# Group norm and attention on one core: both halves' scores ahead of the last values, and other first loads

**Trace summary.** How to read it: one execution, slowest core, us unless ns; L and a number is a source line. 1 busy time by engine, 2 the same in 40 slices (tenths; PEclk the granted TensorE clock), 3 DMA queues, 4 the chain that set the end, 5 groups by cost and what they waited for, 6 DMA issues and landing times.

```text
span 2150.0 us, 28201 instructions
## 1 busy us (share of the span) xinstructions
PE 2130.5 (99%) x9445; PEld 1765.0 (82%) x9445; DVE 1439.2 (67%) x2289; ACT 673.8 (31%) x1118; POOL 797.9 (37%) x470
## 2 busy tenths in 40 slices
PE   7999999999999999999999999999999999999999
PEld 5888888888888888888888888888888888888887
DVE  5875675847668476784757758567674767847555
ACT  3241322414233132331423324132341423314231
POOL 1244343433433334332343434334443343423431
PEclk9999999999999999999999999999999999999999
DMA  7003021130302203021030210302112030210201
GB/s 171 20 24 94 1 74 44 34 83 0 97 20 56 61 5 103 10 62 55 13 104 0 63 54 24 93 0 79 38 52 65 0 99 18 59 59 10 68 1 60
DMA packets 109259, 106.03 MB, mean 49 GB/s; under 512 B 8492, under 2 KB 74032, under 8 KB 109232
## 3 DMA queue, kind: packets, MB, share of 16 engines
q1 hardware_dynamic: 107504, 102.53, 16.9%
q10 hardware_dynamic: 1728, 3.15, 0.6%
HBM read 72.10 MB, written 33.55 MB: 49 GB/s over the span
## 4 chain that ended last, share of the span: by engine, by line
PE 98%; DVE 1%; DMA 1%; SPq 0%; issue 0%; POOL 0%; ACT 0%; DVEq 0%
PE psum L866 22%; PE psum L868 22%; PE psum L867 22%; PE psum L953 11%; PE psum L954 11%; PE psum L955 11%; DMA w_k<-in_L_conv_wk_dram 1%; DVE products L721 0%; DVE xn_lo L553 0%; PE psum L885 0%; PE psum L912 0%; DVE x_t L726 0%; DVE row L621 0%; DVE t_lo L633 0%; DVE m_lo L553 0%
## 5 line engine op out<-in xcount | busy, mean ns | idle before, releaser
L866 PE MATMUL psum<-t_hi,xn_hi 128*128 128x512 f32 x1024 | 399.8, 390 | 0.5 <-DVE v_lo L553 0.5
L868 PE MATMUL psum<-t_hi,xn_lo 128*128 128x512 f32 x1024 | 398.5, 389 | 0.0
L867 PE MATMUL psum<-t_lo,xn_hi 128*128 128x512 f32 x1024 | 398.4, 389 | 0.0
L953 PE MATMUL psum<-v_hi,pt_hi 128*128 128x512 f32 x992 | 385.9, 389 | 0.0
L954 PE MATMUL psum<-v_lo,pt_hi 128*128 128x512 f32 x992 | 385.9, 389 | 0.0
L955 PE MATMUL psum<-v_hi,pt_lo 128*128 128x512 f32 x992 | 385.9, 389 | 0.0
L341 POOL TENSOR_TENSOR x_res<-x_res,out_bias 128x512 f32<-128x512 f32 (+1 forms) x144 | 180.0, 1259 | 434.1 <-issue 232.1
L648 DVE TENSOR_TENSOR top_part<-top_part,score 128x512 f32<-128x512 f32 x192 | 168.5, 878 | 235.9 <-ACT score L463 234.3
L463 ACT ACTIVATE score<-psum 128x512 f32<-128x512 f32 x256 | 151.3, 599 | 467.3 <-PE psum L868 467.3
L363 POOL TENSOR_TENSOR total_part<-total_part,score 128x512 f32<-128x512 f32 x186 | 270.8, 1456 | 46.6 <-ACT score L468 32.6
L468 ACT ACTIVATE score<-score 128x512 f32<-128x512 f32 x256 | 157.5, 633 | 295.6 <-DVE score L664 295.6
(11 more groups left out here) (120 smaller groups left out, 3046.9 us busy)
## 6 DMA issues: line engine op xcount, KB each, us to landing
x_res<-in_x_dram SPq DMA_DIRECT2D x128, 256.0 KB, 2.8
out_dram<-x_res SPq DMA_DIRECT2D x128, 256.0 KB, 2.0
x_blk<-in_x_dram SPq DMA_DIRECT2D x240, 128.0 KB, 3.0
score<-in_x_dram SPq DMA_DIRECT2D x16, 128.0 KB, 8.7
w_v<-in_L_conv_wv_dram ACTq DMA_DIRECT2D x4, 256.0 KB, 13.3
w_p<-in_L_conv_wp_dram ACTq DMA_DIRECT2D x1, 1024.0 KB, 18.3
w_q<-in_L_conv_wq_dram ACTq DMA_DIRECT2D x2, 256.0 KB, 4.8
w_k<-in_L_conv_wk_dram ACTq DMA_DIRECT2D x2, 256.0 KB, 7.9
```

Of the source, the lines that this page charges most:

```text
L866: nc.tensor.matmul(dst, s_hi_, m_hi_, start=n == 0, stop=False)
L867: nc.tensor.matmul(dst, s_hi_, m_lo_, start=False, stop=False)
L868: last = nc.tensor.matmul(dst, s_lo_, m_hi_, start=False, stop=n == len(pairs) - 1)
L953: nc.tensor.matmul(dst, hi[:, m, queries], v_hi[:, m, :], start=m == 0, stop=False)
```

**Old kernel.**

- median of 3 runs: 2151.51 us (2150.71 to 2151.59)
- profiled execution, its own time: 2151.72 us
- its span: 2150.0 us
- TensorE busy: 2130.5 us, 99%, 9445 instructions
- VectorE busy: 1439.2 us, 67%
- ScalarE busy: 673.8 us, 31%
- GpSimd busy: 797.9 us, 37%
- granted TensorE clock, 0:20 us and 20:40 us: 1.00, 1.00
- DMA, 0:20 us and 20:40 us: 207 and 252 GB/s

**Task.**

```python
def _L0_conv_ref(x, gamma, beta, wq, bq, wk, bk, wv, bv, wp, bp):   # x: (16, 32, 32, 512) float32
    xn = group_norm(x, gamma, beta)          # 32 groups, EPS = 0.001
    xf = xn.reshape(B, N, C)                 # N = 1024 tokens, C = 512
    q = xf @ wq + bq
    k = xf @ wk + bk
    v = xf @ wv + bv
    scores = jnp.einsum('bnc,bmc->bnm', q, k) * C ** (-0.5)
    attn = jax.nn.softmax(scores, axis=-1)
    out = jnp.einsum('bnm,bmc->bnc', attn, v)
    out = out @ wp + bp
    return out.reshape(B, H, W, C) + x
```

**Modification.** The first loads have another order and form: wq and wk go first, whole, on SyncE's queue, in the plain order of their rows; x follows; wv and wp are issued by ScalarE later; wk and wq are loaded a second time, in the channel order that the bias vectors need. The product for the output bias on TensorE is replaced by multiplications, additions and an all-reduce on GpSimd. In an image, t of half 0 stands at its own beginning, v tiles 4 to 7 stand behind the scores of half 1, and all eight output tiles follow each other. The scores of each half have a tile of their own, and the low parts are written where that half's scores were, so each waits for GpSimd's sum of that tile. t lies in half 1's tile of high parts.

```diff
-        USES = ([("t", 0, j) for j in range(KC)] + [("v", 0, m) for m in range(2)]
-                + [("s", 0, m) for m in range(NT)] + [("t", 1, j) for j in range(KC)]
-                + [("v", 0, m) for m in range(2, NT)] + [("s", 1, m) for m in range(NT)])
+        USES = ([("t", 0, j) for j in range(KC)] + [("v", 0, m) for m in range(2)]
+                + [("s", 0, m) for m in range(NT)] + [("t", 1, j) for j in range(KC)]
+                + [("v", 0, m) for m in range(2, 4)] + [("s", 1, m) for m in range(NT)]
+                + [("v", 0, m) for m in range(4, NT)])
...
+        with ExitStack() as first_half:
+            score_0 = sb("score_0", [P, NT, BANK], where=first_half)
+        pt_lo_0 = sb("pt_lo_0", [P, NT, BANK], F32R)
...
+        t_hi, t_lo = pt_hi_1[:, 0:KC, :], pt_hi_1[:, KC:NT, :]
...
         def _(sp):
-            load_quarter(0, 0)
-            load_weight(sp, wq, w_q, s_wload[0], LOW)
-            load_weight(sp, wk, w_k, s_wload[1], LOW)
-            for q in range(1, NQ):
+            load_rows(sp, wq, w_q, s_wload[0])
+            load_rows(sp, wk, w_k, s_wload[1])
+            for q in range(NQ):
                 load_quarter(0, q)
...
         def _(pool):
+            pool.wait_ge(s_xl0, KC)
+            for k in range(KC):
+                if k > 1:
+                    pool.wait_ge(s_bias, 2 * k - 1)
+                nc.gpsimd.tensor_scalar(bias_part[:] if k else out_bias[:], w_p[:, k, :], bv_c[:, k:k + 1], None,
+                                        ALU.mult).then_inc(s_bias, 1)
...
+            nc.gpsimd.partition_all_reduce(out_bias[:], out_bias[:], P, ADD).then_inc(s_bias, 1)
...
             def image(b, more):
+                if starts(b):
...
+                else:
+                    for i in range(TH):
+                        residual(b, i)
+                    row_sum(b)
+                    await_top_part(b, 0)
+                    top(b, 0)
                 totals(b, 0)
                 await_total_part(b, 0)
                 total_sum()
+                await_top_part(b, 1)
+                top(b, 1)
                 if more:
                     root(b + 1)
+                totals(b, 1)
+                residual(b, TH)
...
         def _(act):
-            load_weight(act, wq, w_q, s_wload[0], HIGH)
-            load_weight(act, wk, w_k, s_wload[1], HIGH)
...
             setup_hi_parts(SET_WQ, wq_t_hi)
+            load_rows(act, wv, w_v, s_wload[2])
+            load_rows(act, wp, w_p, s_wload[3])
             setup_hi_parts(SET_WK, wk_t_hi)
...
+            act.wait_ge(s_xb[NQ - 1], 16 * NI)
+            load_ordered(act, wk, w_k, s_again[0])
+            setup_hi_parts(SET_A_LAST - (KC - 1), a_hi, KC - 1, KC)
+            load_ordered(act, wq, w_q, s_again[1])
...
             def pt_lo_parts(n, h, first, end):
                 for m in range(first, end):
                     dve.wait_ge(s_pth, (n * NH + h) * NT + m + 1)
+                    dve.wait_ge(s_sum, (n * NH + h) * (NT - 1) + max(m, 1))
+                    lo_part(pt_lo[h][:, m, :], score[h][:, m, :], pt_hi[h][:, m, :], s_ptl)
...
             def image(b, more):                       # VectorE, behind the scores of half 1
+                for m in range(4, NT):
+                    split_lo_part(b, "v", 0, m)
+                    if m == 6:
+                        tile_shift(b, 1)
+                    shifts(b, 1, *SHIFTED.get(("v", 0, m), (0, 0)))
+                totals(b, 0)
                 if more:
                     norm(b + 1)
                 tile_out(b, 0)
+                for j in range(KC):
+                    pt_lo_parts(b, 1, 2 * j, 2 * j + 2)
+                    if more:
+                        xn_lo_parts(b + 1, j, j + 1)
+                    if j:
+                        tile_out(b, j)
...
+            weight_product(SET_A, wq_t_hi, wq_t_lo, wk_t_hi, wk_t_lo, ((s_setr, SET_WK),), 0, KC - 1)
             weight_transpose(SET_WV, w_v, s_wload[2])
-            weight_product(SET_A, wq_t_hi, wq_t_lo, wk_t_hi, wk_t_lo, ((s_setr, SET_WK),))
+            weight_product(SET_A_LAST - (KC - 1), wq_t_hi, wq_t_lo, wk_t_hi, wk_t_lo, (), KC - 1, KC)
+            group_sum(0, 0, mv[:, :, 0])
             parts = (wv_t_hi, wv_t_lo, wp_hi, wp_lo, ((s_setr, SET_WV), (s_wpl, 0)))
-            weight_product(SET_M, *parts, 0, 2)
-            group_sum(0, 0, mv[:, :, 0])
-            weight_product(SET_M, *parts, 2, 3)
+            weight_product(SET_M, *parts, 0, 1)
             group_sum(0, 1, dev[:])
-            weight_product(SET_M, *parts, 3, KC)
-            pe.wait_ge(s_bvl, 1)
-            product(setup_bank(SET_B), [(bv_hi[:, k, :], bv_lo[:, k, :], wp_hi[:, k, :], wp_lo[:, k, :])
-                                        for k in range(KC)]).then_inc(s_set, 1)
+            weight_product(SET_M, *parts, 1, KC)
...
             def image(b, more):                       # TensorE
+                if not starts(b):
+                    for j in range(KC):
+                        t_chunk(b, 0, j)
                 v_tile(b, 0)
                 v_tile(b, 1)
                 for m in range(NT):
                     score_tile(b, 0, m)
                 for j in range(KC):
                     t_chunk(b, 1, j)
-                for m in range(2, NT):
-                    v_tile(b, m)
...
+                v_tile(b, 2)
+                v_tile(b, 3)
                 for m in range(NT):
                     score_tile(b, 1, m)
...
-                for i in range(TH):
-                    out_tile(b, i, more)
-                if more:
-                    for j in range(KC):
-                        t_chunk(b + 1, 0, j)
-                for i in range(TH, NT):
+                for m in range(4, NT):
+                    v_tile(b, m)
+                for i in range(NT):
                     out_tile(b, i, more)
```

More of the change, by code:

```diff
@@ L61, in sem @@
             return ctx.enter_context(nc.semaphore(name))
+        x_t = sb("x_t", [P, KC, N])
+        xn_hi = sb("xn_hi", [P, KC, N], F32R)
+        xn_lo = sb("xn_lo", [P, KC, N], F32R)
+        a_hi = sb("a_hi", [P, KC, C], F32R)
+        a_lo = sb("a_lo", [P, KC, C], F32R)
+        m_hi = sb("m_hi", [P, KC, C], F32R)
+        m_lo = sb("m_lo", [P, KC, C], F32R)
+        (wq_t_hi, wq_t_lo), (wk_t_hi, wk_t_lo) = ([part[:, :, half * C:(half + 1) * C] for part in (xn_hi, xn_lo)]
+                                                  for half in range(2))
+        with ExitStack() as first_half:
+            score_0 = sb("score_0", [P, NT, BANK], where=first_half)
+        pt_lo_0 = sb("pt_lo_0", [P, NT, BANK], F32R)
+        with ExitStack() as setup:
+            vec_rows = sb("vec_rows", [3 * KC, P], where=setup)
+            w_v = sb("w_v", [P, KC, C], where=setup)
+            wv_t_lo, wv_t_hi, wp_lo, wp_hi = (sb(n, [P, KC, C], F32R, where=setup)
+                                              for n in ("wv_t_lo", "wv_t_hi", "wp_lo", "wp_hi"))
+            products = sb("products", [P, C], where=setup)
+            bias_part = sb("bias_part", [P, C], where=setup)
+            bp_wide = sb("bp_wide", [P, C], where=setup)
+            sb("below_probabilities", [P, 384], where=setup)
+            w_p, w_k, w_q = (sb(n, [P, KC, C], where=setup) for n in ("w_p", "w_k", "w_q"))
+            bq_wide, bk_wide = (sb(n, [P, C], where=setup) for n in ("bq_wide", "bk_wide"))
+        pt_hi_1 = sb("pt_hi_1", [P, NT, BANK], F32R)
+        t_hi, t_lo = pt_hi_1[:, 0:KC, :], pt_hi_1[:, KC:NT, :]
+        v_hi = sb("v_hi", [P, NT, C], F32R)
+        v_lo = sb("v_lo", [P, NT, C], F32R)
+        pt_hi_0 = sb("pt_hi_0", [P, NT, BANK], F32R)
+        with ExitStack() as second_half:
+            score_1 = sb("score_1", [P, NT, BANK], where=second_half)
+        pt_lo_1 = sb("pt_lo_1", [P, NT, BANK], F32R)
+        score, pt_hi, pt_lo = (score_0, score_1), (pt_hi_0, pt_hi_1), (pt_lo_0, pt_lo_1)
+        assert NT == 2 * KC
+        x_res = sb("x_res", [P, TH, C])
+        x_blk = sb("x_blk", [P, 2, TQ // SQ * P])
         ident = sb("ident", [P, P])
@@ L101, in group_norm_attention @@
         total_inv = sb("total_inv", [P, NT])
[L105 to L126, removed]
         psum = ctx.enter_context(nc.psum_tensor("psum", [P, 8, BANK], FP32))
@@ L144, in group_norm_attention @@
         s_wpl = sem("wp_lo_ready")
-        s_bvh = sem("bv_hi_ready")
-        s_bvl = sem("bv_lo_ready")
-        s_bias = sem("out_bias_ready")
+        s_again = [sem(f"w_{n}_loaded_in_order") for n in "kq"]
+        s_bias = sem("out_bias_step")
         s_setv = sem("setup_vector_step")
@@ L220, in quarter_of, with load_rows, load_ordered @@
             if starts(n):
-                return score[:, q * NT // NQ:(q + 1) * NT // NQ, :].rearrange("p m n -> p (m n)")
+                return score_0[:, q * NT // NQ:(q + 1) * NT // NQ, :].rearrange("p m n -> p (m n)")
             return x_blk[:, q % 2, :]
         SET_BANKS = 7
-        SET_WQ, SET_WK, SET_WV, SET_A, SET_M, SET_B = (n * KC for n in range(6))
```

(219 more changed lines are left out.)

58 lines of the change are left out of this document (15 added, 43 removed).

**Forecast.** TensorE was taken to bound the kernel, with the steady part at best keeping its pace. Setup gain and the vanished 0.5 us wait together took 4.5 us off 2151.5, giving 2147 us, range 2141 to 2160.

**After the run.** The edit cost 1.1% of the run time.

| | before | after |
|---|---|---|
| median | 2151.41 us (4 runs, 2150.71 to 2151.59) | 2174.48 us (4 runs, 2173.57 to 2175.35) |
| profiled execution: time, span | 2151.72, 2150.0 us | 2175.35, 2173.3 us |
| TensorE busy | 2130.5 us | 2139.3 us |
| VectorE, GpSimd busy | 1439.2, 797.9 us | 1432.9, 815.4 us |
| first score copy of half 0 in four images near 1000 us, spacing | 131.05, 131.05, 131.05 us | 132.89, 132.86, 132.21 us |

The changed kernel is 1.1% slower: ratio 1.0107, 95% interval 1.0095 to 1.0119.

The account below looks back on a forecast made before the run.

Parts of the forecast that it names:

- the steady part: Sixteen images at 131.05 us each, 2096.8 us; TensorE's work per image is no less, only reordered, so no gain there.
- about 1 us in hand: End of half 1: VectorE's last low parts ready 35 to 37 us after the last score, output product needing them at 36.6.
- the 5.84 us of issue ahead of an all-reduce: GpSimd's issue time ahead of the all-reduce before the last low parts; may fall where two all-reduces follow each other.
- The strongest way to the other side: Low parts also wait for GpSimd's sums, slipping 1 us past the need in 15 images: 2162 us; slower had chance 0.25.
- The first t starts about 4 us sooner: Setup: one 2.7 us product goes, first product some 8 us sooner, but image input is not; first t gains about 4 us.
- the old 0.5 us wait: TensorE's one late wait after that for wq in the kernel before; said to go as row sums move behind v.
- the forecast's rate: Setup loads: the table's 207 to 252 GB/s, landing the two megabytes of wq and wk at about 12 us.
- not 28 to 30: Setup loads: x, wv and wp, four megabytes, were to be complete only near 28 to 30 us.

**Why the prediction was wrong.**

The forecast was 2147 us (2141 to 2160); the measured time is 2174.48 us.

**Main cause of the measured outcome.** Behind the scores of half 1, VectorE has a long queue whose last item, the low parts of the probabilities of half 1, feeds an output product. In the new order the low part that TensorE needs first of the last pair comes about 1.4 us too late, and TensorE, the engine that sets the end, stands still once in each of 15 images: 18.7 us of recorded waits, and a spacing of 132.2 to 132.9 us between images where it was 131.05. With the low parts of the next image's xn moved behind those of the probabilities, and nothing else changed, the kernel took 2148.46 us and an image 131.05 us again. What makes the queue late is GpSimd's work beside it, above all at the norm of the next image: its four VectorE instructions took 6.97 us beside GpSimd's sums, against 2.98 us in the kernel before, where GpSimd was idle meanwhile. With those sums cut to an eighth of their columns the norm took 3.08 us, the last low parts came 6.7 us sooner and the kernel took 2148.74 us; with the same cut in the other half's sums, which lie elsewhere, it took 2173.62 us.

**TensorE bounds the kernel, and the steady part can only keep its pace or lose it.** Right. With xn's low parts moved behind, an image took 131.05 us, and with half 1's shift made one v tile sooner 131.06 us: the old pace, and never less.

**The last low parts of half 1 are ready 35 to 37 us after the last score, against a need at 36.6, so no stall and about 1 us in hand.** This is the step that failed. The need was right: the last score's copy began at 1053.98 us and the product would have gone on at 1090.67, 36.7 us later. The low part of the seventh block was ready at about 1092.04 us, 38.1 us later (half of the last pair from 1091.43). The mis-sized term is VectorE's time for the queue ahead of it, and in it the norm, 2.98 us in the trace before and 6.97 here. GpSimd also stretched the instruction ahead of the norm (1.20 us; 0.22 with GpSimd's sums cut to an eighth), the first pair of low parts (2.83 where an undisturbed pair takes 1.28) and, by a residual, one xn low part (2.30 where others take 1.21): 7.6 us in all, 4.0 of them at the norm. The program makes sums and norm coincide: GpSimd's sums of half 1 wait for half 0's totals on VectorE, and the norm is the next item behind those totals (sums from 1071.56, norm from 1072.90 us).

In the kernel before, GpSimd's sums stretched three of the four pairs of low parts (2.45, 2.48 and 2.83 us), 3.9 us in all, and never the norm. Which durations the forecast put into its count it does not say. The measured 38.1 us less the 7.6 us is some 30.5 us (an estimate), so its 35 to 37 us must have held some of the stretch, or another term that was too large; which of the two stays open.

The forecast also thought that the 5.84 us of issue ahead of an all-reduce might fall away where two follow each other. It did: the all-reduce for the shift stood 1.81 us behind the one before it and ended at 1057.64 us, 5.7 us before VectorE used it, so it cost nothing.

The SBUF — State Buffer page of the Trainium skill, under "Who interferes with whom", says that VectorE's `tensor_scalar` can run in a mode that takes the port pair shared with GpSimd, and that whichever of the two issues first blocks the other for its whole instruction. The traces agree: beside the sums one norm instruction and one addition started every 1.7 us, in turn, and a norm instruction took 1.78 us; without them it took some 0.8 us.

**The strongest way to the other side: low parts also wait for GpSimd's sums and slip 1 us past the need in each of 15 images, 2162 us.** The stall was foreseen as a possibility, with a chance of 0.25 for slower; its price was too low, and 2162 us stood outside the forecast's own range. The loss was 1.75 us in each image on average: from the third score copy of image 0 to the end of the span the changed kernel took (2173.3 - 69.19) - (2150.0 - 73.81) = 27.9 us longer, less 1.7 us for image 0 (below), over 15. The waits recorded are 1.25 us on average (18.7/15); the matmuls around a wait were also slower to start. The supposed part of the waits for GpSimd's sums was wrong: in the changed kernel they held VectorE up for 0.7 us in the whole run, and with these waits kept and VectorE's order changed no stall was left.

**The first t starts about 4 us sooner, and the old 0.5 us wait goes.** Right in sum, but in part by luck, as its steps were off both ways. The first v part was copied at 58.37 us in place of 62.21, 3.8 us sooner, and the third score 4.6 us sooner, as the old 0.5 us wait went too. The weights came faster than the forecast's rate (390 GB/s while wq and wk landed), so the first product of A started at 12.98 us in place of 23.12; x, wv and wp were complete at 25.0 us, not 28 to 30. But TensorE then waited 3.5 us for the statistics and made one product of M at half its clock (5.3 us in place of 2.7), and the transposes of wv, which had stood ahead of the first product, now came behind it; that gave much of it back.

**Not in the forecast:** a new wait in image 0. There GpSimd adds the bias and four residuals just when VectorE shifts the scores of half 0, two shifts took 3.37 us in place of 1.29, and ScalarE, busy with their exps, copied the scores of half 1 late. The kernel with xn's low parts moved behind shows what this costs: from the third score of image 0 to the end of the span it took 2146.8 - 68.93 = 2077.9 us and the kernel before 2150.0 - 73.81 = 2076.2, and the later images are equally long in both within 0.1 us, so image 0 costs about 1.7 us. Without the stall the new kernel is therefore only 2.6 us faster than the kernel before (2148.46 against 2151.03 us, the latter from 25 runs in the same series). That this wait comes from the residuals is read from the trace and was not tried.

**What to carry to other kernels.**

When work moves to another place in the order, take its durations from a stretch in which the same neighbours run, above all for VectorE instructions that will lie beside GpSimd. Where one engine's queue feeds the bounding engine with about 1 us to spare, put first what it waits for and last what is needed later: moving four instructions back was worth 26 us here. A margin is counted at the last item of the queue, and a miss is paid once for each pass of the loop, here at more than the wait that the profile records (1.75 against 1.25 us).

**What the runs showed of the hardware.**

- GpSimd beside VectorE: four 128x1024 `tensor_scalar` instructions took 6.97 us beside 512-column GpSimd additions, 3.08 us beside 64-column ones, 2.98 us beside none. They delayed GpSimd too, but less: 1.62 us an addition against 1.29 undisturbed. A pair of 128x512 low parts, each made from two tiles, took 2.83 us beside the additions and 1.28 us without.
- TensorE's clock: in the changed kernel it waited 3.5 us for the first statistics, until 29.47 us, and 0.6 us more, and the twelve matmuls from 30.66 us started 0.43 us apart, at a granted clock of 0.50, which is 1.2 of 2.4 GHz; from 36 us on they were 0.23 us apart again. That product took 5.3 us in place of 2.7:

```profile
30.00:36.00 6.00, 5.39 (x15) 4.25 (x14) 3.42 (x9) 0.00 (x0) 0.00 (x0) 0.50 0.98 200
36.00:50.00 14.00, 14.00 (x64) 11.61 (x63) 11.03 (x24) 5.28 (x9) 6.75 (x5) 0.99 0.50 150
```

  These are stretches of the changed kernel: from and to, width, then busy time and instructions of TensorE, its weight load, VectorE, ScalarE and GpSimd, the granted clock, DMA share and GB/s. Before the change TensorE did not wait there, and its clock was 1.00.
- Two all-reduces of GpSimd in a row do not pay the gap ahead of each. In image 0 of the changed kernel the second began as the first ended, where a lone one stands behind some 6 us of issue:

```profile
121.86 4.68 POOL L370 PARTITION_ALL_REDUCE total_part<-total_part  x1 [6.14 <-issue]
126.45 1.88 POOL L351 PARTITION_ALL_REDUCE shift<-top_part  x1
```
